# An audio tower on one core: the next group's convolution spread between the stages of a step, two biases as one-row matmuls, and a copy on ScalarE

**Profile.** How to read it: one execution, slowest core, us unless ns; L and a number is a source line. 1 busy time by engine, 2 the same in 40 slices (tenths; PEclk the granted TensorE clock), 3 DMA queues, 4 the chain that set the end, 5 groups by cost and what they waited for, 6 DMA issues and landing times.

```text
span 1022.3 us, 26670 instructions
## 1 busy us (share of the span) xinstructions
PE 945.4 (92%) x7970; PEld 919.5 (90%) x7970; DVE 856.1 (84%) x1813; ACT 628.0 (61%) x1467; POOL 267.0 (26%) x221
## 2 busy tenths in 40 slices
PE   6799973499999999999999999999999999999985
PEld 5677762499999999999999999999999999999974
DVE  3997987389888888888888888888888888888954
ACT  1443341486766677777776667777777666777731
POOL 3167677101212111111121212122121121112213
PEclk9997875599999999999999999999999999999999
DMA  8999995231000100000016775200000001000001
GB/s 329 397 402 379 371 344 177 68 88 27 11 11 10 13 10 12 12 10 10 10 27 178 217 250 166 57 13 10 10 10 10 10 10 13 10 13 11 6 3 11
DMA packets 57223, 95.36 MB, mean 93 GB/s; under 512 B 9256, under 2 KB 38920, under 8 KB 57064
## 3 DMA queue, kind: packets, MB, share of 16 engines
q1 hardware_dynamic: 42440, 86.56, 24.1%
q0 software_dynamic: 14752, 8.44, 6.2%
HBM read 267.40 MB, written 32.82 MB: 294 GB/s over the span
## 4 chain that ended last, share of the span: by engine, by line
PE 84%; DVE 9%; POOL 3%; issue 2%; DMA 1%; ACT 1%; SPq 0%; DVEq 0%; POOLq 0%
PE bank L1047 51%; PE bank L1059 26%; PE bank L381 3%; POOL routed L652 2%; DVE wst L347 2%; PE bank L1036 1%; DMA wg<-wgate 1%; DVE feat_mid L1431 0%; DVE wb L347 0%; DVE feat_mid L1425 0%; PE bank L406 0%; DVE st L722 0%; PE bank L447 0%; PE bank L476 0%; DVE st L805 0%
## 5 line engine op out<-in xcount | busy, mean ns | idle before, releaser
L1047 PE MATMUL bank<-feat_in,wb 128*128 128x128 f32 x4752 | 544.1, 276 | 4.0 <-DVE feat_in L1385 4.0
L1047 PEld LDWEIGHTS bank<-feat_in,wb 128*128 128x128 f32 x4752 | 538.7, 193 | 4.2 <-DVE feat_in L1385 4.2
L1059 PE MATMUL bank<-wb,feat_mid 128*128 128x128 f32 x2376 | 278.4, 277 | 11.0 <-DVE feat_mid L1431 11.0
L1059 PEld LDWEIGHTS bank<-wb,feat_mid 128*128 128x128 f32 x2376 | 272.4, 193 | 11.8 <-DVE feat_mid L1431 11.8
L1232 POOL DMA_INDIRECT out<-ye,tag x66 | 123.3, 1868 | 487.2 <-ACT ye L1168 452.0
L1141 ACT ACTIVATE g<-bank 128x256 f32<-128x256 f32 x66 | 25.3, 383 | 230.0 <-PE bank L1047 230.0
L1425 DVE SCALAR_TENSOR_TENSOR feat_mid<-u_mid,p_mid 128x256 f32<-128x256 f32 x264 | 94.5, 421 | 2.3
L1109 ACT ACTIVATE dist_mid<-u_mid 128x256 f32<-128x256 f32 x264 | 87.4, 404 | 1.4 <-DVE u_mid L1393 1.4
L652 POOL DMA_INDIRECT routed<-rows,pos x64 | 81.7, 1276 | 22.0 <-issue 21.4
L1240 POOL DMA_DIRECT2D tag<-routed x66 | 37.3, 566 | 186.7 <-DMA out<-ye,tag 175.3
L1352 DVE SCALAR_TENSOR_TENSOR feat_in<-th_in,u_in 128x128 f32<-128x128 f32 x66 | 19.3, 292 | 74.2 <-PE bank L1047 74.2
(11 more groups left out here) (134 smaller groups left out, 951.6 us busy)
## 6 DMA issues: line engine op xcount, KB each, us to landing
wb<-w_scaled SPq DMA_DIRECT2D x390, 512.0 KB
wst<-wraw SPq DMA_DIRECT2D x48, 576.0 KB, 8.0
wb<-wbase SPq DMA_DIRECT2D x396, 64.0 KB
w_scaled<-wst SPq DMA_DIRECT2D x42, 512.0 KB, 8.3
xr<-routed SPq DMA_DIRECT2D x66, 64.0 KB, 1.9
xs<-x SPq DMA_DIRECT2D x8, 250.0 KB, 6.5
out<-h SPq DMA_DIRECT2D x8, 234.0 KB
tag<-routed POOLq DMA_DIRECT2D x66, 1.0 KB, 2.0
```

The costliest lines, as they stand in the source:

```text
L1047: mm = pe.matmul(hid_ps[p][k // 2][:, k % 2, :], wb[k][:, c, :], feat_in[p][:, c, :], start=(c == 0), stop=(c == KC - 1))
L1059: mm = pe.matmul(y_ps[p], feat_mid[p][:, c, f, :], wb[4 + f][:, c, :], start=(f == 0 and c == 0), stop=(f == 1 and c == KC - 1))
```

**Timings so far.**

| what | value |
|---|---|
| median of 3 runs | 1021.94 us (1019.05 to 1023.86) |
| the profiled execution's own time | 1024.0 us, span 1022.3 us |
| TensorE matmul (PE) busy | 945.4 us (92%) |
| VectorE (DVE) busy | 856.1 us (84%) |
| ScalarE (ACT) busy | 628.0 us (61%) |
| GpSimd (POOL) busy | 267.0 us (26%) |
| mean granted TensorE clock | 0.953 of full speed |

**Reference program.**

```python
h = relu(tanh(conv(x) * scale) + bias)                 # 32 x 117 x 128
# attention on _layernorm(h): k, v, q; state = 0.9 * state + 0.1 * outer(k_t, v_t)
# mem_t = q_t @ state(before t);  out = mem @ Wo + bo
h = h + _L0_attn_ref(_layernorm(h), ...)
h = h + _L0_ffn_ref(_layernorm(h), ...)                # top 2 of 8 experts, spline features
```

**Modification.** Convolution of group 0 is done whole in the setup. In step `it` TensorE now computes the convolution of group `it+1`, one of its four pieces behind each of four stages: the transposes, v, the scores and the output. The input of a group is loaded one step earlier in SyncE's program. The bias of v enters as a matmul of one row (a row of ones times bvo, 512 columns) that opens the accumulation in PSUM, and the bias of the output likewise; the four matmuls of the stage accumulate onto it. v is then a plain copy, made by ScalarE instead of VectorE. `hb` (the relu plus the output bias) is gone from VectorE; h2 adds h itself.

```diff
@@ pe_v
+            pe.matmul(v_ps, const("ones", 1)[:, 0:S], bvo[0:1].unsqueeze(1).broadcast_to([1, GB, D]),
+                      start=True, stop=False, skip_group_check=True)
             for b in range(GB):
-                mm = pe.matmul(v_ps[:, b, :], xnT[p][:, b * S:(b + 1) * S], wvo[:], start=True, stop=True)
+                mm = pe.matmul(v_ps[:, b, :], xnT[p][:, b * S:(b + 1) * S], wvo[:], start=False, stop=True,
+                               skip_group_check=True)
@@ pe_o
+            pe.wait_ge(s["kT_ready"], g + 1)
+            pe.matmul(o_ps, const("ones", 1)[:, 0:S], const("b_o", 1).unsqueeze(1).broadcast_to([1, GB, D]),
+                      start=True, stop=False, skip_group_check=True)
             pe.wait_ge(s["am_ready"], g + 1)
             pe.wait_ge(s["v_ready"], g + 1)
             for b in range(GB):
-                mm = pe.matmul(o_ps[:, b, :], am[p][:, b, :], v[p][:, b, :], start=True, stop=True)
+                mm = pe.matmul(o_ps[:, b, :], am[p][:, b, :], v[p][:, b, :], start=False, stop=True,
+                               skip_group_check=True)
@@ act_tanh
-                act.wait_ge(s["hb_ready"], g - 1)
+                act.wait_ge(s["h_ready"], g - 1)
+        def act_v(act, g):
...
+            act.wait_ge(s["v_done"], g + 1)
+            if due(g - 1):
+                act.wait_ge(s["o_done"], g - 1)
+            nc.scalar.activation(v[p][:], v_ps, ACT.Copy).then_inc(s["v_ready"], 1)
-        def dve_hb(dve, g):
...
-            nc.vector.scalar_tensor_tensor(hb[p][:], y[p][:], 0.0, ob, ALU.max, ALU.add
-                                           ).then_inc(s["hb_ready"], 1)
-        def dve_v(dve, g):
...
-            nc.vector.tensor_tensor(v[p][:], v_ps, bvo[:].unsqueeze(1).broadcast_to([S, GB, D]),
-                                    ALU.add).then_inc(s["v_ready"], 1)
@@ dve_h2
-            nc.vector.tensor_tensor(h2[p][:], o_ps, hb[p][:], ALU.add).then_inc(s["h2_ready"], 1)
+            nc.vector.tensor_tensor(h2[p][:], o_ps, h[p][:], ALU.add).then_inc(s["h2_ready"], 1)
@@ block.sync
-                if it > 0:
-                    sp_group(sp, it + 1)
+                sp_group(sp, it + 2)
@@ block.tensor
             pe_setup(pe)
+            pe_conv(pe, 0, 2)
+            pe_conv(pe, 0, 3)
             for it in range(NSTEP):
-                if it > 0:
-                    pe_conv(pe, it, 0)
-                    pe_conv(pe, it, 1)
-                pe_conv(pe, it, 2)
                 pe_xnT(pe, it - 1)
-                pe_conv(pe, it, 3)
+                pe_conv(pe, it + 1, 0)
                 pe_kq(pe, it - 1)
                 pe_x2T(pe, it - 2)
                 pe_v(pe, it - 1)
+                pe_conv(pe, it + 1, 1)
                 pe_logits(pe, it - 2)
                 pe_scores(pe, it - 1)
+                pe_conv(pe, it + 1, 2)
                 pe_o(pe, it - 1)
+                pe_conv(pe, it + 1, 3)
                 pe_places(pe, it - 2)
@@ block.scalar, in each step
                 act_q(act, it - 1)
+                act_v(act, it - 1)
                 act_e2(act, it - 2)
@@ block.vector, in each step
                 dve_h(dve, it)
-                dve_v(dve, it - 1)
...
                 dve_rows(dve, it - 2)
-                dve_hb(dve, it)
```

More of the change, by code:

```diff
@@ L149, in audio_tower @@
         h = [sb(f"h{p}", [S, GB, D]) for p in range(2)]
-        hb = [sb(f"hb{p}", [S, GB, D]) for p in range(2)]
         st1 = [sb(f"st1{p}", [S, GB, 6]) for p in range(2)]
@@ L236, in audio_tower @@
             "wnorm_eps", "winv_ready", "wscale_ready", "wvo_done", "wvo_ready", "bvo_ready", "conv_done", "tanh_done", "y_biased", "h_ready",
-            "hb_ready", "stats1", "aggr1", "var1", "rstd1_ready", "shift1_ready", "xn_ready", "xnT_done", "xnT_ready",
+            "stats1", "aggr1", "var1", "rstd1_ready", "shift1_ready", "xn_ready", "xnT_done", "xnT_ready",
             "q_done", "k_done", "v_done", "qT_ready", "kT_ready", "v_ready", "scores_done", "am_ready", "o_done", "h2_ready", "stats2", "aggr2", "var2", "rstd2_ready", "shift2_ready",
@@ L564, in act_q @@
             nc.scalar.activation(qT[p][:], qT_ps, ACT.Identity, bias=ba[:, 1:2]).then_inc(s["qT_ready"], 1)
+        def act_v(act, g):
+            if not 0 <= g < NG:
+                return
+            p = g % 2
+            act.wait_ge(s["v_done"], g + 1)
+            if due(g - 1):
+                act.wait_ge(s["o_done"], g - 1)
+            nc.scalar.activation(v[p][:], v_ps, ACT.Copy).then_inc(s["v_ready"], 1)
         def act_x2(act, g):
@@ L791, in dve_h2 @@
             dve.wait_ge(s["o_done"], g + 1)
-            dve.wait_ge(s["hb_ready"], g + 1)
             if due(g - 1):
```

**Estimate beforehand.** The prediction took VectorE to bound the steady group steps most of the time, with TensorE becoming the limit after the change. 17 us saved less 8 given back made about 9 us less: 1012.5 us, range 1003 to 1022.

**Effect.** Run time went up by 1.0%.

The change made the kernel slower: 1032.87 us median (1031.50 to 1033.08) against 1022.12 us, ratio 1.0105 (95% interval 1.0086 to 1.0124). The forecast was 1012.5 us. Each ratio in this document is to runs of the kernel before that were taken beside it, so differences between kernels go by ratios and not by medians. The profiled execution has a span of 1031.0 us, 8.7 us more than before.

The account below looks back on a forecast made before the run.

Parts of the forecast that it names:

- The convolution done a group ahead frees the wait for tanh: Group phase, VectorE: tanh starts early, so about 6 us of the 8.3 us of waits for y go.
- So 17 us are saved: Group phase: v and hb off VectorE, some 10 us, plus about 6 us of waits for y and 1 us for v.
- TensorE becomes the limit at about 15 us a step, and the two one-row matmuls give back 7 us there and 1 us at the end: Group phase: one-row matmuls add up to 2.6 us a step on TensorE; v's bias adds about 1 us in the last steps.
- Strongest way to the other side: Group steps: low clock and two extra matmuls set steps of 19 us or more, ending near 1029 us; slower given 0.13.
- Full DMA engines cap the gain: Group steps: DMA share is 1.02, so if steps shorten far, scaling waits for weights; no size given.
- ScalarE has room for the copy of v: Group phase: ScalarE can take over v's copy, 685 ns on VectorE; no cost counted.

**Why the prediction was wrong.**

The forecast was 1012.5 us, 9 us faster; the kernel became 10.7 us slower (ratio 1.0105). The main cause is the two one-row bias matmuls on TensorE in the new order of the convolution: with them taken out, so that the two biases are missing from the result, and all else as changed, the kernel took 1020.22 us, ratio 0.9969 to the kernel before. They cost 1.36%, some 13.9 us. When the same matmuls were given 117 rows in place of one, same columns, same place, same result, the kernel took 1023.82 us, ratio 1.0022: 0.83%, some 8.5 us, came back, and 0.53%, some 5.4 us, is what the bias matmuls cost even so. The intervals of these ratios are about 0.2% wide either way, so each split is good to some 3 us.

Two things came back with the 117 rows, and no run parts them. One is the clock. In the kernel after, TensorE was busy 16.39 of 17.10 us of the last attention chain and the granted clock was 0.50 throughout; with 117 rows it rose within the chain, which took 12.20 us. The clock alone makes 5.6 us there: with the convolution in its old order the clock came back ahead of the first one-row matmul, and the chain, the same matmuls in it, took 11.50 us. The other is the length at full clock: v's bias and the four matmuls of v hold TensorE 2.01 us with one row and 1.73 us with 117, the output's 2.01 and 1.82 us, and with the transposes ahead it is 0.56 us a step, by my estimate up to 4.5 us over eight groups. Why the stages with one row are longer was not shown.

Point by point:

- *The convolution done a group ahead frees the wait for tanh.* Right: VectorE's wait for y fell from 8.3 to 2.0 us.
- *So 17 us are saved.* This step failed: it counted VectorE's freed time as time of the kernel. With all that was to be saved and no one-row matmul, the change gains 0.3%, some 3 us. VectorE's waits for logits and scores rose from 2.8 to 17.1 us in that kernel: the freed time came back as a wait for TensorE. With the new order alone they rose to 7.9 us, while the waits for y and v fell from 9.7 to 4.8 us, and the kernel took 1021.15 us, ratio 0.9977: harmless, and small.
- *TensorE becomes the limit at about 15 us a step, and the two one-row matmuls give back 7 us there and 1 us at the end.* This term was mis-sized: they cost some 13.9 us. Their busy time was well estimated, 19.8 us in all or 2.5 us a step against up to 2.6; but the five steps from y of group 2 to y of group 7 took 17.0 us each (84.80 in all), and 16.4 us without them (82.12 in all), not 15. And the clock was not in the term: the last attention chain took 9.9 us before, 11.5 us with the one-row matmuls where the clock came back, which is near the 1 us forecast, and 17.1 us in the kernel after, where it did not and the scores alone took 1.90 us against 1.05 with 117 rows.
- *Strongest way to the other side: the clock stays low in the steps, each takes 19 us or more, and the time ends near 1029 us.* The right mechanism in the wrong place, and that the number is near is luck. In the profiled steps the clock was 0.94 after against 0.82 before, and the five steps were 2.1 us shorter in all. The loss stands in the first attention step (18.30 against 12.22 us) and in the last stretch up to the expert phase (57.63 against 52.09 us). Of the former some 4 us are chance: the clock was down there before the first one-row matmul, and another run with the same program in that step took 14.22 us.
- *Full DMA engines cap the gain.* Not tested; no wait of VectorE for weights appears among its longest.
- *ScalarE has room for the copy of v.* Right: 598 ns each, and the output's matmuls are not seen waiting for v.

Left out for the last group alone the one-row matmuls gave back some 2 us (1030.00 us), and in its profiled run the clock had fallen in the step before, which still had them; left out for the first group alone, nothing in the median (1035.26 us). So the cost is not that of one group's chain. One thing stays open: with the convolution in its old order the same one-row matmuls took 1021.75 us in the median, ratio 1.0007, with runs from 1018.60 us at a mean granted clock of 0.966 to 1033.32 us at 0.950. With the first group's left out, one run of ten took 1022.58 us at 0.967 and the others 1031.35 us or more at 0.945 to 0.952. So one program has both outcomes, and the time goes with the clock. The kernel after took 1031.5 us or more all four times, with 117 rows 1027.14 us or less all ten times. What makes the clock come back in time in one execution and not in another was not settled, nor whether the rows decide it by themselves.

The Trainium skill, "TensorE: Matmul & The Clock Gate", section "What's actually happening", says that the lower clock is the default state and that activity of the engine releases it. The two levels agree with the windows here (0.50 and 1.00); that TensorE was busy by the profile's rows did not bring the clock back in 17 us. The same page, section "Why this matters for your kernels", says that a matmul of 32 rows takes the same time as one of 128. For one row against 117 the trace comes near that and no more: at full clock v's bias is 1.11 us with one row and 1.02 us with 117, and the stage it opens is 2.01 against 1.73 us.

**What to carry to other kernels.**

A bias as a one-row matmul costs TensorE its columns, 512 of them about as much as the four matmuls it starts, so it can pay only where TensorE waits anyway. Where it has to be, the identity times a tile of the bias gives the same sum for the same columns and here gave back 8.5 us, through the clock and through shorter stages together. And the time that an engine is spared counts only up to the next engine's chain: walk the loop from output to transposes and back, and count what stands in it. A stretch of one execution is weak evidence where the clock moves: a step that took 18.30 us with the one-row matmuls and 14.11 us without took 14.22 us with them in another run, whose program is the same in that step.

**What the runs showed of the hardware.**

Not expected: TensorE at 0.50 of its clock through 17.10 us in which it was busy 16.39 us, with one-row matmuls at 2.05 us each among the others. With 117 rows in their place the clock was at full level 7.5 us after the chain began (transposes at 144.86, v at full speed from 152.33). With none in the last chain it came back during v, which began 5.75 us after the transposes did (151.42 to 157.17) and took 1.48 us. One-row matmuls do not hold the clock down each time: in the first attention step of the kernel after it rose during v's bias (1.31 us for the pair, against 2.05 at half clock), and in the steady steps it stayed up through both of them (1.11 us each).

Also not expected: at full clock a matmul of one row and 512 columns with the four matmuls behind it held TensorE 2.01 us, and with 117 rows 1.73 us (v) and 1.82 us (output).
